# Expert tiles of a macaron block: the order of work on three engines

### What is the reference?

```python
def moe_ff(x, gate_w, w1, w2, w3):          # 16 x 256 rows of 128, 8 experts, hidden 256
    xf = x.reshape(b * t, d)
    scores = xf @ gate_w
    topk_scores, topk_idx = jax.lax.top_k(scores, 2)
    topk_probs = jax.nn.softmax(topk_scores, axis=-1)
    weight = jnp.sum(jax.nn.one_hot(topk_idx, EXPERTS, dtype=xf.dtype) * topk_probs[..., None], axis=1)
    h = jax.nn.silu(jnp.einsum('td,edh->eth', xf, w1)) * jnp.einsum('td,edh->eth', xf, w2)
    out_e = jnp.einsum('eth,ehd->etd', h, w3)
    out = jnp.einsum('etd,te->td', out_e, weight)
...
x = x + 0.5 * ffn(layernorm(x))    # attention, then moe_ff on its layernorm
x = x + linear_attention(layernorm(x))
x = x + 0.5 * ffn(layernorm(x))
```

### What does the change do?

The order of the steps in the three engines' expert loops. On TensorE the turn of the rows stood between the load of the register with the expert's number and `up`, one tile ahead of it; now it stands behind `up`, two tiles ahead of it, and the load comes right before the `up` that uses it. `down` follows two tiles behind `up`, as before. On ScalarE `high` runs two tiles ahead of `hid_high` instead of one, `silu` one ahead instead of none, and `y_read` stands before `silu`. On VectorE `full` and `x_low` run two tiles ahead of `product` instead of one, and `hid_low` stands between them instead of behind `product`. No instruction, buffer or wait is added.

```diff
@@ -636,18 +636,26 @@
                     ins.then_inc(m["down_done"], 1)
 
                 pe.wait_ge(m["tabled"], 1)
+
+                def expert(t):
+                    return pe.value_load(tab_e[0:1, t:t + 1], min_val=0, max_val=E - 1)
+
                 turn(0)
+                turn(1)
                 e_of = [None] * NTI
+                e_of[0] = expert(0)
+                up(0, e_of[0])
+                turn(2)
                 for t in range(NTI):
-                    e_of[t] = pe.value_load(tab_e[0:1, t:t + 1], min_val=0, max_val=E - 1)
                     if t + 1 < NTI:
-                        turn(t + 1)
-                    up(t, e_of[t])
-                    if t >= 2:
-                        down(t - 2, e_of[t - 2])
-                        e_of[t - 2] = None
-                for t in (NTI - 2, NTI - 1):
-                    down(t, e_of[t])
+                        e_of[t + 1] = expert(t + 1)
+                        up(t + 1, e_of[t + 1])
+                    if t + 3 < NTI:
+                        turn(t + 3)
+                    if t:
+                        down(t - 1, e_of[t - 1])
+                        e_of[t - 1] = None
+                down(NTI - 1, e_of[NTI - 1])
 
             pe.wait_ge(consts, 1)
             for n, ph in enumerate(phases):
@@ -942,12 +950,15 @@
                     nc.scalar.copy(hid_hi[:, t % 2, :], hid[:, t % 2, :]).then_inc(m["hid_hi_in"], 1)
 
                 high(0)
+                high(1)
+                silu(0)
                 for t in range(NTI):
-                    if t + 1 < NTI:
-                        high(t + 1)
-                    silu(t)
+                    if t + 2 < NTI:
+                        high(t + 2)
                     if t >= 2:
                         y_read(t - 2)
+                    if t + 1 < NTI:
+                        silu(t + 1)
                     hid_high(t)
                 y_read(NTI - 2)
                 y_read(NTI - 1)
@@ -1430,15 +1441,17 @@
                 tables()
                 if m is mixtures[0]:
                     split_low(2)
-                full(0)
-                x_low(0)
+                for t in range(2):
+                    full(t)
+                    x_low(t)
                 for t in range(NTI):
-                    if t + 1 < NTI:
-                        full(t + 1)
-                        x_low(t + 1)
-                    product(t)
+                    if t + 2 < NTI:
+                        full(t + 2)
                     if t:
                         hid_low(t - 1)
+                    if t + 2 < NTI:
+                        x_low(t + 2)
+                    product(t)
                     address(t)
                 hid_low(NTI - 1)
                 probabilities()
```

### Where does the old version spend its time?

The page is one execution under the profiler, slowest core; times in us unless marked ns, Lnnn a source line. Parts: engine busy times, 40 slices in busy tenths (PEclk is TensorE's granted clock), DMA queues, the critical chain, the costliest instruction groups (busy, mean ns, idle before and its releaser), DMA issues.

```text
span 1221.7 us, 33752 instructions
## 1 busy us (share of the span) xinstructions
PE 985.2 (81%) x11612; PEld 726.5 (59%) x11612; DVE 1000.7 (82%) x2199; ACT 804.4 (66%) x1282; POOL 605.2 (50%) x871
## 2 busy tenths in 40 slices
PE   2799999999639995666888876899999998399970
PEld 2567777777426664455455555577777776266650
DVE  6689999999858885765588875799999999478876
ACT  2669989899625554555565545698888898255550
POOL 4402777777836665210043331016777777556660
PEclk9999999999759998666898877999999999599995
DMA  3674334446023332343122103411111110123327
GB/s 104 204 240 127 116 118 123 122 120 170 23 55 89 88 89 68 114 134 99 57 60 71 52 19 112 148 37 46 55 50 41 47 54 22 52 75 88 89 62 212
DMA packets 146340, 111.58 MB, mean 91 GB/s; under 512 B 15664, under 2 KB 140848, under 8 KB 146224
## 3 DMA queue, kind: packets, MB, share of 16 engines
q1 hardware_dynamic: 124080, 78.70, 22.8%
q0 software_dynamic: 9088, 18.76, 4.7%
q10 hardware_dynamic: 13056, 12.59, 2.9%
HBM read 43.49 MB, written 59.82 MB: 85 GB/s over the span
## 4 chain that ended last, share of the span: by engine, by line
PE 29%; DVE 21%; issue 17%; POOL 14%; ACT 14%; DMA 3%; ACTq 1%; DVEq 1%; SPq 0%; POOLq 0%
POOL ys L1598 4%; PE banks L472 4%; ACT pf L775 4%; PE bank_pv L520 3%; PE banks L479 3%; POOL rs L1573 3%; DVE p_lo L1406 3%; ACT pf L929 3%; DVE pf L1413 2%; PE banks L476 2%; PE banks L457 2%; DVE x_all L1049 2%; PE banks L492 2%; PE banks L495 2%; POOL xs L1530 2%
## 5 line engine op out<-in xcount | busy, mean ns | idle before, releaser
L1103 DVE TENSOR_TENSOR p_lo<-pf,p_hi 128x1536 f16<-128x1536 f32 x128 | 225.1, 1759 | 5.4 <-ACT p_hi L792 5.2
L775 ACT ACTIVATE pf<-banks 128x1536 f32<-128x1536 f32 x128 | 185.3, 1447 | 45.3 <-PE banks L479 38.6
L1598 POOL DMA_INDIRECT ys<-y_out,dest x156 | 149.7, 959 | 117.7 <-ACT y_out L935 92.7
L1530 POOL DMA_INDIRECT xs<-n_all,slot x128 | 173.1, 1353 | 54.6 <-issue 36.0
L792 ACT CAST p_hi<-pf 128x1536 f16<-128x1536 f32 x128 | 189.2, 1478 | 2.0
L479 PEld LDWEIGHTS banks<-ident,negm 128*128 128x128 f16 x1536 | 117.8, 97 | 77.4 <-issue 0.6
L472 PE MATMUL banks<-qst,kst 96*128 96x512 f16 x384 | 146.4, 381 | 16.0 <-ACT pf L775 15.1
L1086 DVE TENSOR_REDUCE negm<-banks 128x4 f16<-128x1024 f32 x128 | 153.5, 1199 | 6.3 <-PE banks L457 6.0
L479 PE MATMUL banks<-ident,negm 128*128 128x128 f16 x1536 | 147.9, 218 | 0.0
L457 PE MATMUL banks<-kst,qst 96*128 96x128 f16 x1536 | 128.3, 219 | 0.0
L457 PEld LDWEIGHTS banks<-kst,qst 96*128 96x128 f16 x1536 | 107.9, 97 | 31.4 <-issue 0.6
(11 more groups left out here) (221 smaller groups left out, 2479.4 us busy)
## 6 DMA issues: line engine op xcount, KB each, us to landing
xs<-zeros SPq DMA_DIRECT2D x128, 130.0 KB
qk_d<-p_hi ACTq DMA_DIRECT2D x48, 256.0 KB, 2.1
x_nats<-xs SPq DMA_DIRECT2D x78, 130.0 KB
qst<-qk_d SPq DMA_DIRECT2D x192, 48.0 KB
kst<-qk_d SPq DMA_DIRECT2D x48, 192.0 KB
pf<-ys SPq DMA_DIRECT2D x32, 256.0 KB, 3.0
v_hl<-v_all SPq DMA_DIRECT2D x48, 136.0 KB
qk_d<-p_lo SPq DMA_DIRECT2D x96, 64.0 KB, 1.7
```

What stands on the lines that cost most here:

```text
L775: nc.scalar.activation(pf[:, g % 2, :, :, :].rearrange(flat), banks_t[:, :, :].rearrange("p a b -> p (a b)"), ACT.Exp, scale=HD ** -0.5).t ...
L1103: nc.vector.tensor_tensor(lo, pf[:, g % 2, :, :, :].rearrange(flat), hi, ALU.subtract)\
L1530: nc.gpsimd.indirect_dma_start(xs, bass.IndirectOffsetOnAxis(ap=slot[:, T * b + t, k:k + 1], axis=0), n2_all[:, T * b + t, :], None).then_ ...
L1598: nc.gpsimd.indirect_dma_start(ys, bass.IndirectOffsetOnAxis(ap=dest[:, t % YB, h:h + 1], axis=0), y_out[:, t % YB, h, :], None).then_inc( ...
```

### How fast was the old version?

| | before |
|---|---|
| median of three runs, us | 1228.24 (1222.32 to 1228.6) |
| profiled execution, us | 1223.47 |
| its span, us | 1221.7 |
| busy over the span: PE, DVE, ACT, POOL | 985.2, 1000.7, 804.4, 605.2 us (81%, 82%, 66%, 50%) |
| expert stages, first and last matmul of `up`, us | 356.7 (first stage) to 1183.8 (second stage) |
| busy in 400 to 420 us (first expert stage): PE, DVE, ACT, POOL | 18.56, 16.18, 11.60, 12.87 us of 20 |
| granted TensorE clock in 400 to 420 us | 1.00 |

### Faster or slower?

Change in run time: -2.9%.

| | before | after |
|---|---|---|
| median in the comparison, us | 1226.56 (4 runs, 1222.32 to 1228.6) | 1190.97 (4 runs, 1187.64 to 1193.1) |
| ratio, 95% interval | | 0.9711 (0.9678 to 0.9743) |
| span of the profiled execution, us | 1221.7 | 1191.4 |
| first to last scatter, first expert stage, us | 366.1 to 482.2 | 366.0 to 465.1 |
| first to last scatter, second expert stage, us | 1075.8 to 1192.2 | 1061.7 to 1161.1 |

The kernel is 35.6 us faster. In the traces each of the two stages lost 17.0 us (116.1 to 99.1, 116.4 to 99.4), together 34.0 us. The two spans differ by only 30.3 us, mainly because the stretch between the stages, which no kernel of this study changes, took 3.2 us longer in the trace after; from the last product up of the first stage to the first of the second it took 592.6 to 596.1 us in all the traces.

What follows compares the result with a forecast made beforehand. VectorE and ScalarE were taken to bound the 3.05 us tile; at about 2.75 us, 0.30 us over some 37 steady tiles in two stages gives 22 us: 1228.2 - 22 = 1206 us, between 1191 and 1221.

Steps and rivals of the forecast that it cites:

- The ring of VectorE and ScalarE: Both expert stages: VectorE and ScalarE waiting on each other set the 3.05 us tile, with 0.47 us of VectorE idle.
- The hidden rows' subtraction covers the cast: On VectorE, 0.68 us of work put between scaling and subtraction outlasts ScalarE's 0.41 us cast, removing 0.47 us of idle.
- Silu held behind the cast: On ScalarE, silu stands behind the rows' cast and ends only as the multiply starts; the change runs it a tile ahead.
- a tile of 2.75 us: Expert stages: expected tile time after the change, 0.30 us less over some 37 steady tiles in two stages, 22 us.
- TensorE's 2.83 us a tile: TensorE's work per tile, from 18.56 of 20 us busy, though that counts modelled ends; ranked third, after GpSimd.
- VectorE's bound: Expert stages: without the 0.47 us wait, VectorE could run a tile in 2.58 us or a little less.
- The register load directly before the product up: On TensorE, a 378 ns load with 151 ns of register work before the product needing it; part expected to stay bare.
- The 3.15 us a tile: Slower case: TensorE's load and register work, 0.53 us, fully bare before each product up; 1236 us; slower given 0.03.
- GpSimd as the next engine: Expert stages: two scatters a tile at 0.957 us with 0.30 us of issue between, about 2.5 us.

### Why was the prediction right in direction and short in size?

**The ring of VectorE and ScalarE set the tile: right.** In the kernel before, a tile took 3.05 us, with VectorE idle for 0.47 us until ScalarE had cast the rows; the multiply behind it waited also for silu, which followed that cast and ended last. With TensorE's new order alone, that idle stayed and the kernel took 1226.0 us, as before.

**The hidden rows' subtraction covers the cast: right, and it is one half of the main cause.** The change puts this subtraction between the scaling of the rows and their own subtraction, so that cast and silu run under it. With only that subtraction put back behind the multiply, the kernel took 1225.34 us, and all of the gain was gone; the idle before the rows' subtraction was back, at 0.66 us. That ring was a longer one than before's, over TensorE as well, since the cast there stood behind a silu that waited for the product up.

**What the prediction took for granted: that TensorE turns the rows in time.** It counted TensorE's time a tile, but not when in the tile the turn comes. With VectorE and ScalarE as changed and TensorE's order put back, the kernel took 1219.82 us, since VectorE then waited some 0.56 us a tile for the turn; with the turn alone moved one tile further ahead in that kernel, it took 1191.96 us. So the main cause of the 35.6 us is that VectorE waits neither for the cast nor for the turn any more: it takes both the hidden rows' subtraction in that place and the turn two tiles ahead, and either one put back costs nearly the whole gain (all of it and 31 us).

**Silu held behind the cast was a second wait to be removed: nearly nothing.** With silu alone put back the kernel took 1195.76 us. Most of those 5 to 7 us are at the start of the stages, 2.2 and 1.7 us, and less than 1 us a stage is in the tiles. Silu ahead without the subtraction in its place gained nothing either (1225.34 us).

**The step that failed in size: a tile of 2.75 us, with a gain of 0.30 us.** It came to 2.58 us, a gain of 0.47 us, and 0.47 x 37 x 2 = 34.8 us instead of 22 us; the time of 1190.97 us falls on the very edge of the range, 1191 us. The term that was mis-sized is TensorE's 2.83 us a tile, read from its busy share (18.56 of 20 us). The same matmuls fill 18.36 of 20 us after, at 2.58 us a tile, and that is 2.37 us a tile. The ends of matmuls in the records are modelled, so matmuls that follow each other slowly fill the row about as well as those that follow fast. The starts show it, first before and then after:

```profile
403.82 0.35 PE L631 MATMUL bank_mx<-w3s,p_hi 128*128 x2
...
404.60 0.22 PE L631 MATMUL bank_mx<-w3s,p_lo 128*128 x1
405.05 0.41 PE L602 MATMUL banks<-ident,x_nats 128*128 128x128 f32 x2 [0.23 <-issue]
```

```profile
402.35 0.28 PE L631 MATMUL bank_mx<-w3s,p_hi 128*128 x2
...
402.96 0.22 PE L631 MATMUL bank_mx<-w3s,p_lo 128*128 x1
```

The twelve matmuls of a product down spread over 0.78 us before (403.82 to 404.60) and over 0.61 us after (402.35 to 402.96), with an equal duration of 0.22 us each. That 2.58 us is also the 3.05 - 0.47 us that the prediction gave as VectorE's bound is chance: TensorE's queue sets it, since a second register load per tile lengthened the gap in that queue by 0.68 us and the tile by 0.69 us, and VectorE still waits some 0.2 us in about every second tile, for the cast of the hidden rows.

The Trainium skill, page "Perfetto Trace Analysis", section "Identifying the Most-Contended Engine", says that the busy share of matmuls is a poor measure of TensorE's room and names two others instead, one of them the busy share of the weight loads. The traces agree: matmuls stood at 93% before and 92% after, while weight loads went from 13.46 to 15.71 of 20 us, a factor of 1.17, about that of the tiles (3.05 / 2.58 = 1.18). Even so they stood at only 79% when TensorE's queue set the tile; the row of weight loads is idle there for 0.37 us a tile, at the register load (11.9 us over 32 tiles).

**The register load directly before the product up: it does stand bare in part, as forecast.** The gap there is 0.43 us from the start of one matmul to that of the next (402.96 to 403.39), and a second load added costs 0.69 us. But it was bare before too, ahead of the turn (404.60 to 405.05), so that moving it cost nothing: with the load ahead of the turn again and the turn two tiles ahead, the kernel took 1191.96 us. The 3.15 us a tile that the prediction named for a slower kernel is not the sum of its own terms, as 2.83 + 0.53 is 3.36.

**GpSimd as the next engine, at about 2.5 us: right in size.** It does not set the tile, but its two scatters now come to 2.57 us a tile with hardly any wait left, beside TensorE's 2.58 us. By these rows, a shorter queue on TensorE alone would gain little; no run here tried it.

### What carries over to other kernels?

Where two engines hand a tile to and fro, look for the idle of the one behind the short step of the other, and put into it a step that is ready anyway; then check that the step's own inputs are made early enough, since the ring otherwise closes again through a third engine. Running ahead helped here only once the engine that makes the inputs ran as far ahead: one tile more of lookahead in a turn of 0.2 to 0.4 us decided over about 28 us. For what a matmul engine can still take, read the distances between the starts of its matmuls, or the busy share of its weight loads, not its busy time, and add what its queue does besides.

### What was not expected of the hardware?

- A second register load per tile on TensorE's queue cost 0.69 us, though its three records come to 0.304 + 0.151 + 0.018 = 0.473 us. About 0.2 us of it is in no record. The Trainium skill, page "Perfetto Trace Analysis", section "Sequencer-only Instruction (DRAIN, etc)", says that the record of an instruction which the sequencer itself runs covers its execution alone. These 0.2 us fit that; what they consist of, no run here shows.
- The scatters became a little slower: 0.957 us each before and 0.979 us after. A shorter stage alone does not account for it, as with the register load made twice, the slowest kernel here, they took 0.998 us each (370 to 450 us). The cause was not looked for.
